# Two shared expert halves added before one down product

**Trace summary.** The page is one execution under the profiler, slowest core; times in us unless marked ns, Lnnn a source line. Parts: engine busy times, 40 slices in busy tenths (PEclk is TensorE's granted clock), DMA queues, the critical chain, the costliest instruction groups (busy, mean ns, idle before and its releaser), DMA issues. The chain is left out here.

```text
span 594.2 us, 9726 instructions
## 1 busy us (share of the span) xinstructions
PE 434.4 (73%) x3293; PEld 324.6 (55%) x3293; DVE 473.2 (80%) x876; ACT 244.4 (41%) x407; POOL 231.1 (39%) x175
## 2 busy tenths in 40 slices
PE   3387574768778647910449667569999999999993
PEld 0175563426455333400425556458888887897883
DVE  6575999699999796779773769974877779779775
ACT  1157875550000142792461579813422224224220
POOL 7822545686999400038430345643011111110011
PEclk9779787798999685975559897969899999999998
DMA  8100000001111110000000122220000000000000
GB/s 329 74 2 0 2 1 1 3 4 46 44 45 45 44 45 14 1 0 1 0 0 1 54 58 59 59 61 2 1 1 1 2 0 1 2 2 18 19 19 18
DMA packets 20636, 16.02 MB, mean 27 GB/s; under 512 B 2288, under 2 KB 19056, under 8 KB 20208
## 3 DMA queue, kind: packets, MB, share of 16 engines
q1 hardware_dynamic: 20592, 15.44, 8.1%
HBM read 14.39 MB, written 1.05 MB: 26 GB/s over the span
## 5 line engine op out<-in xcount | busy, mean ns | idle before, releaser
L1187 ACT ACTIVATE arena<-PS,small 128x512 f32<-128x512 f32 x64 | 44.0, 688 | 117.2 <-PE PS L1112 117.1
L1127 PE MATMUL PS<-t_moe,arena 128*128 128x128 f32 x512 | 70.0, 280 | 1.5 <-DVE arena L1295 1.5
L1127 PEld LDWEIGHTS PS<-t_moe,arena 128*128 128x128 f32 x512 | 65.3, 193 | 8.4 <-DVE arena L1295 4.5
L1295 DVE SCALAR_TENSOR_TENSOR arena<-PS,t_moe,arena 128x512 f32<-128x512 f32 x64 | 48.0, 750 | 26.2 <-issue 19.2
L668 POOL TENSOR_TENSOR arena<-arena 128x448 f32<-128x448 f32 (+17 forms) x56 | 60.4, 1112 | 11.4 <-DVE arena L706 10.6
L469 POOL TENSOR_TENSOR arena<-arena,small 128x1024 f32<-128x1024 f32 x16 | 30.6, 1915 | 73.9 <-DVE small L500 39.3
L1315 DVE SCALAR_TENSOR_TENSOR arena<-PS,arena 128x128 f32<-128x128 f32 x192 | 53.7, 343 | 3.8 <-PE PS L1127 3.7
L1110 PE MATMUL PS<-mod_high,powers 128*128 128x512 f32 x128 | 56.2, 439 | 0.0
L366 PE MATMUL PS<-arena 128*128 128x128 f32 x256 | 39.9, 321 | 22.2 <-ACT arena L423 22.2
L592 PE MATMUL PS<-mod_high,powers 128*128 128x512 f32 (+9 forms) x88 | 41.1, 468 | 16.7 <-DVE arena L706 9.9
L366 PEld LDWEIGHTS PS<-arena 128*128 128x128 f32 x256 | 38.3, 233 | 26.1 <-ACT arena L423 25.5
(11 more groups left out here) (263 smaller groups left out, 1010.3 us busy)
## 6 DMA issues: line engine op xcount, KB each, us to landing
chosen<-w_subject SPq DMA_DIRECT2D x64, 64.0 KB, 1.8
chosen<-w_category SPq DMA_DIRECT2D x64, 64.0 KB, 1.8
t_moe<-moe_w SPq DMA_DIRECT2D x1, 1625.5 KB, 12.7
X<-x_fm SPq DMA_DIRECT2D x1, 1024.0 KB, 6.2
chosen<-x_tm SPq DMA_DIRECT2D x1, 1024.0 KB, 8.2
out<-arena SPq DMA_DIRECT2D x4, 256.0 KB, 2.3
t_attn<-attn SPq DMA_DIRECT2D x2, 321.5 KB, 9.0
t_ffn<-ffn_w SPq DMA_DIRECT2D x1, 576.0 KB, 10.1
```

The source lines that it names most:

```text
L1127: ins = pe.matmul(to[:, t * P:(t + 1) * P], HH[u % 3][:, t * P:(t + 1) * P], w, start=k >= 2 or (k == 0 and t == 0), stop=k >= 2, skip_gro ...
L1187: act.activation(SB[u % 3], bank(2 + u % 2), ACT.Silu, bias=gbias[:, k:k + 1]).then_inc(mo["s"], 1)
L1295: dve.scalar_tensor_tensor(HH[u % 3], bank(u % 2), bias, SB[u % 3], ALU.add, ALU.mult).then_inc(mo["hh"], 1)
```

**Starting point.**

| what | value |
|---|---|
| time, median of 3 runs | 596.29 us (595.54 to 599.6) |
| profiled execution: own time, span | 595.99 us, 594.2 us |
| PE busy | 434.4 us (73%) |
| PEld busy | 324.6 us (55%) |
| DVE busy | 473.2 us (80%) |
| ACT busy | 244.4 us (41%) |
| POOL busy | 231.1 us (39%) |
| mean granted TensorE clock | 0.864 of full speed |

**Computes.**

```python
for j in range(C):
    residual = xf
    gate = xf @ router_W[j] + router_b[j]
    _, ids = top_k(gate + gate_bias[j], 2)
    sel = (ids[:, :, None] == arange(E)).any(axis=1)
    weights = softmax(where(sel, gate, -inf), axis=-1)
    h = einsum('nh,ehi->eni', xf, exp_Wup) + exp_bup[:, None, :]
    h = silu(einsum('eni,eij->enj', h, exp_Wg) + exp_bg[:, None, :]) * h
    eo = einsum('eni,eih->enh', h, exp_Wdown) + exp_bdown[:, None, :]
    combined = einsum('ne,enh->nh', weights, eo)
    s = (xf @ share_Wup + share_bup).reshape(-1, 2, I)
    s = silu(s @ share_Wg + share_bg) * s
    share_out = (s @ share_Wdown + share_bdown).sum(axis=1)
    y = residual + combined + share_out
    xf = y * rsqrt(mean(y * y, axis=-1, keepdims=True) + EPS) * norm_w[j]
```

**Modification.** GpSimd adds the two shared hidden products of a chunk in place, into the buffer of the second half, and TensorE does one down product for the sum, issued behind the down product of the next routed expert; the two down products of the halves are gone. VectorE's reuse of the first half's buffer now waits for GpSimd's addition, and the counts of finished down products are numbered anew. GpSimd's addition stands in its program ahead of the second and third split of the first chunk, and behind the power of the chunk before in the others. A new semaphore `hs` counts the additions.

```diff
@@ -1074,6 +1074,12 @@
 
             return u // UN, u % UN, ORDER[u % UN]
 
+        DOWN_AT = {0: 1, 3: 2, 1: 3, 2: 3, 4: 4, 5: 5, 6: 6, 7: 7}
+
+        def downs(u):
+
+            return (UN - 1) * (u // UN) + DOWN_AT[u % UN]
+
         def piece(t, k):
             return t[:, k * P:(k + 1) * P]
 
@@ -1114,18 +1120,23 @@
             def down(u):
                 n, _, k = unit(u)
                 pe.wait_ge(mo["hh"], u + 1)
-                if k >= 2:
-                    v = E * n + k - 2
-                    if v >= 2:
-                        pe.wait_ge(mo["eo"], v - 1)
-                    to, w = bank(4 + v % 2), piece(MW["Wdn"], k - 2)
-                else:
-                    if n and k == 0:
-                        pe.wait_ge(mo["y"], n)
-                    to, w = bank(6), MW["Sdn"]
+                v = E * n + k - 2
+                if v >= 2:
+                    pe.wait_ge(mo["eo"], v - 1)
+                to, w = bank(4 + v % 2), piece(MW["Wdn"], k - 2)
                 for t in range(TPC):
-                    ins = pe.matmul(to[:, t * P:(t + 1) * P], HH[u % 3][:, t * P:(t + 1) * P], w,
-                                    start=k >= 2 or (k == 0 and t == 0), stop=k >= 2, skip_group_check=True)
+                    ins = pe.matmul(to[:, t * P:(t + 1) * P], HH[u % 3][:, t * P:(t + 1) * P], w, start=True, stop=True,
+                                    skip_group_check=True)
+                ins.then_inc(mo["dn_ps"], 1)
+
+            def down_shared(n):
+                pe.wait_ge(mo["hs"], n + 1)
+                if n:
+                    pe.wait_ge(mo["y"], n)
+                held = HH[(UN * n + 2) % 3]
+                for t in range(TPC):
+                    ins = pe.matmul(bank(6)[:, t * P:(t + 1) * P], held[:, t * P:(t + 1) * P], MW["Sdn"],
+                                    start=t == 0, stop=False, skip_group_check=True)
                 ins.then_inc(mo["dn_ps"], 1)
 
             def tail(n):
@@ -1175,7 +1186,10 @@
                 if u + 1 < ALL:
                     up_gate(u + 1)
                 beside(u // UN, u % UN)
-                down(u)
+                if u % UN not in (1, 2):
+                    down(u)
+                if u % UN == 3:
+                    down_shared(u // UN)
             tail(NCH - 1)
 
         def moe_act(act):
@@ -1217,13 +1231,22 @@
                 pool.wait_ge(mo["xhigh"], n)
                 pool.tensor_tensor(low, x, high.bitcast(f32), ALU.subtract).then_inc(mo["xsplit"], 1)
 
-            for n in range(1, CH):
+            def add_shared(n):
+                first, second = HH[(UN * n + 1) % 3], HH[(UN * n + 2) % 3]
+                pool.wait_ge(mo["hh"], UN * n + 3)
+                pool.tensor_tensor(second, first, second, ALU.add).then_inc(mo["hs"], 1)
+
+            split(1)
+            add_shared(0)
+            for n in range(2, CH):
                 split(n)
             for n in range(NCH):
                 pool.wait_ge(mo["y"], n + 1)
                 pool.tensor_tensor(YSQ, Y, Y, ALU.mult).then_inc(mo["sq"], 1)
                 pool.wait_ge(mo["ss"], n + 1)
                 pool.tensor_tensor(rstd, ss, half, ALU.pow).then_inc(mo["rstd"], 1)
+                if n + 1 < NCH:
+                    add_shared(n + 1)
                 if n < CH:
                     split(CH + n)
 
@@ -1290,8 +1313,10 @@
                 bias = MW["sbup"][:, k:k + 1] if k < 2 else MW["bup"][:, k - 2:k - 1]
                 dve.wait_ge(mo["up_ps"], u + 1)
                 dve.wait_ge(mo["s"], u + 1)
-                if u >= 3:
-                    dve.wait_ge(mo["dn_ps"], u - 2)
+                if u >= 3 and (u - 3) % UN == 1:
+                    dve.wait_ge(mo["hs"], (u - 3) // UN + 1)
+                elif u >= 3:
+                    dve.wait_ge(mo["dn_ps"], downs(u - 3))
                 dve.scalar_tensor_tensor(HH[u % 3], bank(u % 2), bias, SB[u % 3], ALU.add, ALU.mult).then_inc(mo["hh"], 1)
 
             def combine(u):
@@ -1301,7 +1326,7 @@
                     return
                 e = k - 2
                 v = E * n + e
-                dve.wait_ge(mo["dn_ps"], u + 1)
+                dve.wait_ge(mo["dn_ps"], downs(u))
                 if v:
                     dve.wait_ge(mo["eo"], v)
                 if e == 0 and n:
@@ -1319,7 +1344,6 @@
             def total(n):
                 dve.wait_ge(mo["eo"], E * (n + 1))
                 dve.wait_ge(mo["acc_ps"], n + 1)
-                dve.wait_ge(mo["dn_ps"], UN * n + 3)
                 if n:
                     dve.wait_ge(mo["normed"], n)
                 dve.tensor_tensor(Y, ACC, bank(6), ALU.add).then_inc(mo["y"], 1)
```

More of the change, by code:

```diff
@@ L177, in program @@
                 "xhigh", "xsplit", "up_ps", "gt_ps", "s", "hh", "dn_ps", "eo", "acc_ps", "y", "sq", "ss", "rstd",
-                "normed", "tr_ps", "xf", "fin", "half")
+                "normed", "tr_ps", "xf", "fin", "half", "hs")
         block = es.enter_context(nc.Block())
```

**Forecast.** TensorE looked busy nearly all the time, but VectorE's fixed chain was taken to bind at chunk starts: the 6.5 us of removed down products becomes waiting, about 0.1 us per chunk is lost, about +1 us in all: 597.0 us, range 593.5 to 599.8.

**Effect.** Slower: a run takes 1.5% more time than it did.

The changed kernel took 607.25 us (median of 6 runs, 601.87 to 608.24) against 597.94 us of the kernel before (6 runs): ratio 1.0147, 95% interval 1.0102 to 1.0191. It is slower.

A forecast was written before the change was run, and what follows sets the result against it.

The forecast's parts named there:

- VectorE's order binds in most chunks: Around a chunk's first four units, VectorE's fixed-order work for the chunk before binds, so the removed 0.81 us becomes TensorE waiting.
- about 0.1 us per chunk: Net loss at a chunk's start: the next up-and-gate product starts at 574.82 instead of 574.74; about +1 us in all.
- falls into time in which it is idle: GpSimd's addition, about 1.04 us by its multiply of the same size, falls into GpSimd's idle time.
- its other side: Addition stretches VectorE's work or delays power or hidden product by 1 us per chunk: about 604 us; slower by over 1% 0.08.

**Why the prediction was wrong.**

The prediction was 597.0 us, no change beyond 1%; the changed kernel took 607.25 us, 1.0147 of the kernel before. It became slower because GpSimd's new addition was issued right behind the power, 0.07 us ahead of VectorE's norm, and the norm's first instruction stood still while it ran: 1.38 us instead of 0.35, and 2.17 us instead of 1.14 us for the norm, in seven of eight chunks. With the addition held back until the norm had finished, and nothing else altered, the seven chunks of the expert stage behind its first took 147.36 us, where the kernel before took 147.46 us and the changed one 153.51 us, and the whole kernel took 1.002 of the kernel before (0.9972 to 1.0069) instead of 1.0147. An addition of unrelated constants, put at the same place in the kernel before, stretched the norm to 2.16 us as well.

- **That VectorE's order binds in most chunks, and TensorE gains next to nothing, was right; its size was partly luck.** The prediction said that VectorE's fixed order around a chunk's start (combine, total, sum of squares, two shared hidden products, norm, then the second routed hidden product, which it calls the third) binds there, so that the 0.81 us of a down product becomes waiting of TensorE. It put the net loss at about 0.1 us per chunk, a little more where routing work lengthens VectorE's chain, about 1 us in all. Without the addition (the first half left out of the sum) the kernel took 1.0002 of the kernel before (0.9955 to 1.0049), and 147.34 us for the seven chunks. An ordinary chunk (one of the first two of the seven) lost 0.3 us (20.36 to 20.67 us) rather than 0.1, mostly because the down product that has to wait for its hidden product took a slot of 1.00 us (576.51 to 577.51 with the addition held back) instead of 0.81. The two chunks in which TensorE also forms the router's logits gained 0.85 us each (22.72 to 21.87 us), where the prediction saw a loss; a shorter norm changed nothing in them, so VectorE's norm does not bind there. The stage's first chunk, with no chunk before to finish, gained 0.84 us. Five chunks lost 0.24 to 0.39 us each and three gained 0.85, so that the sum near zero is in part a cancellation. With the norm cut to a quarter on top of that, the seven chunks took 1.70 us less: the chain did bind, in its part ahead of the norm as well as in the norm.
- **The step that failed** is the sentence that the addition "falls into time in which it is idle", which put its cost at nothing. It priced the addition by GpSimd's own idle time and asked nothing of the neighbour. (It also took 1.04 us for it, from GpSimd's multiply of the same size; it took 1.29 us.) The addition was placed on the instant at which the power releases the norm, so the two could not but meet, and the norm lies on the chain that the same prediction had named as the one that binds. In a chunk without the logits no slack is left behind the norm once the shared down products are gone, so the 1.03 us counted in full in these five: without the addition an ordinary chunk took 20.67 us, with it 21.70. In the two chunks with the logits about 0.45 us of it counted. In the kernel before, with its two down products still in place, the same stretch cost only 0.44 us of an ordinary chunk. The two halves of the change made each other dearer.
- **The prediction named this as its other side** ("if that addition stretches VectorE's work beside it or delays the power or the hidden product that waits for it by 1 us in each chunk: about 604 us") and gave slower than 1% a chance of 0.08. The mechanism and its size were right, 1.03 us in seven chunks; the chance was not. The trace before could have shown it. No GpSimd instruction ran beside the norm there, so its 1.14 us said nothing about company. GpSimd's multiply of the same size ran beside a hidden product and the start of the combines, which kept their 0.75 and 1.12 us; those take one large input from PSUM, while the norm takes both from SBUF. But in the two chunks with the logits the same multiply met a small multiplication of VectorE with both inputs in SBUF. That line took 0.26 us for 128x96 in the first chunk, alone, and 0.80 us for half of that beside the multiply:

```profile
424.97 0.26 DVE L1284 TENSOR_TENSOR arena<-arena 128x96 f32<-128x96 f32 x1
...
502.37 1.04 POOL L1224 TENSOR_TENSOR arena<-arena 128x512 f32<-128x512 f32 x1 [9.32 <-DVE arena L1325]
...
502.68 0.80 DVE L1284 TENSOR_TENSOR arena<-arena 128x48 f32<-128x48 f32 x1
```

- The Trainium skill's page "SBUF — State Buffer", section "Who interferes with whom", says that a VectorE instruction with two SBUF inputs contends with a GpSimd instruction that reads SBUF, that the ports they share are an exclusive lock, and that the order of issue decides which of the two blocks. The traces agree: the addition began first, and of the four instructions of the norm only the first is long, by 1.03 us beside an addition of 1.29 us; the other three, which began after the addition had ended, keep 0.34 us. It stood rather than ran slowly, as far as the recorded ends tell, for they follow the addition's end: the norm's first instruction ended 0.16 us behind the addition, and a smaller VectorE instruction in the first chunk 0.11 us behind it, though they had begun 0.07 and 0.24 us behind its start.
- **The size of the result:** 8.8 us by the ratio (0.0147 x 597.94), of which the seven chunks behind the stage's first show 6.05 us. The rest lies ahead of the changed code, as far as two profiled executions tell: after the change the stage began 4.8 us later. With like mean granted clock, 0.857 to 0.859, the executions took 606.97 to 608.24 us after and 600.86 to 601.49 us before, 6.3 us apart by their medians. Of the changed kernel's six runs four were at these lower clocks (0.859 or less), of the 29 of the kernel before that the ratios count nine; whether both sets come from one chip is not on record. Whether the change itself has a part in that clock was not tested; the kernels with the addition moved or left out, whose earlier stages are the same, began the stage at 412.9 and 413.7 us, and still had the time of the kernel before. So the cause of the later beginning stays open.

**What to carry to other kernels.**

Before moving work to an idle engine, look which instruction of VectorE, its neighbour here, runs at that moment, how many of its inputs lie in SBUF, and whether it is on the chain that binds: here an addition of 1.29 us on an idle GpSimd cost 1.03 us of VectorE's chain, and one wait that shifted it behind the norm gave the loss back. Such a stall shows as a longer instruction, not as idle time, so compare minimum, median and maximum of a line's durations (337, 341 and 1381 ns for the norm) and not its waits alone. And take a removed piece of work for a gain only where its engine binds: eight down products, 6.5 us of a TensorE that looked full, gained about 1 us of the stage's eight chunks even without the addition, and that in the three chunks where VectorE's chain did not bind.

**What was not expected of the hardware.**

A GpSimd addition of 128x512 float32 stops a VectorE instruction that has both inputs in SBUF, for 1.03 us of its 1.29 us. It did not slow one whose large input comes from PSUM: with the addition behind the norm a hidden product that began 0.44 us behind it took 0.75 us. The combines are the same operation as the norm on the same 128x128 shape, with one input from PSUM; all 192 in the changed kernel took 327 to 352 ns, some of them beside other GpSimd instructions of 128x512. That the place of the inputs decides is so far borne out, but no run moved an input of one and the same instruction. In the first chunk the addition met a small VectorE addition of 128x96, which took 1.23 us, where it had taken 0.26 us in the kernel before (first row):

```profile
421.69 0.26 DVE L1270 TENSOR_TENSOR arena<-arena 128x96 f32<-128x96 f32 x1
```

```profile
426.45 1.23 DVE L1293 TENSOR_TENSOR arena<-arena 128x96 f32<-128x96 f32 x1
```

The other way round the addition itself took little harm (1.28 us behind the norm, with nothing of that kind beside it); minimum, median and maximum in ns over the eight chunks:

```profile
L1237 POOL TENSOR_TENSOR arena<-arena x8: 1289/1294/1357, 426.2 to 580.9; 128x512 f32<-128x512 f32 x8
```
